# Layer 3 of a graph network on one core: rows fetched by a one-hot product in place of an indirect transfer

## The chip, the core and the metric

The kernel runs on one core of one Trainium2 chip, all in float32. Its time is device microseconds (us) of one execution, the median of several runs. Engines are named as in the profile: PE is TensorE (PEld its weight loads), DVE is VectorE, ACT is ScalarE, POOL is GpSimd, SP is SyncE; a q behind a name is the engine's sequencer, which also issues transfers.

## The reference, cut to what matters

Four graph layers work on 3125 nodes with 160 features (64 scalars, 32 vectors of three) and 103125 edges; the edges are sorted by their target node `dst`. Only layer 3 is touched:

```python
s, v = s @ W_nl0, einsum('nmi,mk->nki', v, W_nl1)
sh1 = SQRT3 * edge_attr / norm(edge_attr)
w0, w1, w2, w3, w4 = split(relu(edge_feature @ W_fc1) @ W_fc2, [64, 128, 160, 192])
xs, xv = s[dst], v[dst]
tp = concatenate([w0 * xs, w3 * dot(xv, sh1) / 3**.5,
                  (w1 * xs)[:, :, None] * sh1, w2 * xv, w4 * cross(xv, sh1) / 2**.5])
agg = segment_sum(tp, src, num_segments=N) / 32
```

So an edge reads the row of its sorted end `dst` and adds 480 numbers to the row of its unsorted end `src`. Linear layers and gates follow for each node.

## The kernel before, in words

The program runs phases one after the other, with a barrier of all engines between them: tables, layers 0 and 1 (`unit_pass`), `direction_phase` (L1994), layer 2, and layer 3 as `node_pre`, `edge_pass` and `node_post`. `node_pre` writes a table of 3200 rows of 224 numbers to DRAM (64 scalars, then five blocks of 32, the first two vector components being there twice).

`edge_pass` (L713) takes 103424 edges as 808 tiles of 128, four tiles to a group, 202 groups, two groups to a turn of the loop with buffers b = 0 and 1. For each group:

- SP loads the edge features, the directions (from `direction6`, which `direction_phase` wrote) and the `src` numbers spread over 128 partitions (L764 to L768).
- POOL gathers the 128 table rows of each tile by an indirect transfer (L790), four to a group, for the group after the next; and adds the finished messages of each tile to one of four accumulators `agg[t]` in DRAM by an indirect transfer that accumulates (L799), four to a group. It is one queue in program order: `gather(i + 1, b)`, then `scatter(i, b)`. A scatter into `agg[t]` waits until the one before it there has landed.
- PE makes the hidden layer (L940), the edge weights (L946, 224 columns for a tile) and, for each tile, the sums over edges with equal `src` (L953, 480 columns, with a 128 x 128 one-hot matrix `Sk`). Every float32 product shows as two MATMUL rows.
- DVE makes `Sk` (L840) and the flags for repeated rows (L845, L847), dot and cross products for the group (L857 to L864), then three products of weights and features for each tile (L871, L872, L875), and the row indices of the scatter (L890).
- ACT scales the gathered scalars by the directions (L907 to L910, five instructions for each tile of the next group) and copies each tile's sums out of PSUM (L915), which waits for the scatter that last read this copy's buffer `msg[t]`.

```python
def ahead_then_out(g, ni, nb):
    for t in range(TG):
        evacuate(g, t)
        scaled(ni, nb, t)
```

Of the kernel before, what the change touches and what calls it, by code (L numbers as in the profile page):

```python
# [5 lines left out]
F32 = mybir.dt.float32  # L6
I32 = mybir.dt.int32
# [705 lines left out]
def edge_pass(nc, T, D, S, L, meta, sh_dram, keys, attrT, wA_dram, wB_dram, table, agg, hid_func, hid_scale,  # L713
              cross, in_order):
# [5 lines left out]
    K2, H2 = wA_dram.shape  # L720
    H, W = wB_dram.shape
    HE = GE // 2
    width, msg_w = table.shape[1], agg[0].shape[1]
    names = ["w_loaded", "all_loaded", "all_step", "ones_ready", "index_ready", "in_free0", "in_free1", "in_loaded0", "in_loaded1", "s_ready",
             "hid_ready", "hid_done", "w_ready", "dve_step", "q_ready", "p_ready", "agg_ready", "msg_ready", "idx_ready"]
    with phase(nc, names) as s, ExitStack() as st:
        def sb(n, sh, dt=F32):
            return st.enter_context(nc.sbuf_tensor(f"{L}e_{n}", sh, dt))
        in_free = [s["in_free0"], s["in_free1"]]
        in_loaded = [s["in_loaded0"], s["in_loaded1"]]  # L730
        gathered, fetched = T["gathered"], T["gathered_count"]
        added, summed = T["added"], T["added_count"]
        wA, wB = sb("wA", [K2, H2]), sb("wB", [H2, W])
        at = [sb(f"at{b}", [K2, HE]) for b in range(2)]
        row = [sb(f"row{b}", [P, GE], I32) for b in range(2)]

        every = [sb(n, [P, S.tiles + 2 * TG], I32) for n in ("rows", "keys", "before")]
        keyf, spare = sb("keyf", [P, S.tiles]), sb("spare", [P, S.tiles])
        mi = [sb(f"mi{b}", [P, TG], I32) for b in range(2)]
        sh = [sb(f"sh{b}", [P, TG, 6]) for b in range(2)]  # L740
        G = [sb(f"G{b}", [P, TG, width]) for b in range(2)]
# [3 lines left out]
        rep = sb("rep", [P, TG])  # L745
        off = sb("off", [P, TG])
        junk = sb("junk", [P, P])
        idx = [sb(f"idx{b}", [P, TG], I32) for b in range(2)]
        Sk = [sb(f"S{b}", [P, TG, P]) for b in range(2)]
        prod = [sb(f"prod{t}", [P, msg_w]) for t in range(TG)]  # L750
        msg = [sb(f"msg{t}", [P, msg_w]) for t in range(TG)]
        HID = [T["bank"][0], T["bank"][1]]
        WPS = [T["bank"][n][:, 0:W] for n in (2, 3, 6, 7)]
        AGG = [T["bank"][4], T["bank"][5]]
        last = S.pairs - 1
        steps = (1 if in_order else 2 + TG) + (5 if cross else 3)
# [4 lines left out]
        with nc.Block() as block:  # L761
            @block.sync
            def _(sp):
                def load(i, b):  # L764
                    g = i * 2 + b
                    sp.dma_start(at[b][:, :], attrT[:, bass.ds(g * HE, HE)]).then_inc(in_loaded[b], 16)
                    sp.dma_start(sh[b][:, :, :], sh_dram[bass.ds(g * P, P), :].rearrange("p (t k) -> p t k", k=6)).then_inc(in_loaded[b], 16)
                    sp.dma_start(row[b][:, :], keys[:, bass.ds(g * GE, GE)].partition_broadcast(P)).then_inc(in_loaded[b], 16)  # L768
# [3 lines left out]
                for n, columns in enumerate(every):  # L772
                    sp.dma_start(columns[:, :], meta[n]).then_inc(s["all_loaded"], 16)
                load(0, 0)
                load(0, 1)
                with sp.Fori(1, S.pairs) as i:
                    for b in range(2):

                        sp.wait_ge(in_free[b], i)
                        sp.sem_inc(T["past"], 1)  # L780
                        load(i, b)

            @block.gpsimd
            def _(pool):
                def gather(i, b):

                    pool.wait_ge(s["index_ready"], i * 2 + b + 1)
                    pool.sem_inc(T["past"], 1)
                    for t in range(TG):
                        pool.indirect_dma_start(G[b][:, t, :], None, table, bass.IndirectOffsetOnAxis(mi[b][:, t:t + 1], 0)).then_inc(gathered[b], 16)  # L790

                def scatter(i, b):
                    g = i * 2 + b
# [7 lines left out]
                gather(0, 0)  # L801
                gather(0, 1)
                with pool.Fori(0, last) as i:
                    for b in range(2):
                        gather(i + 1, b)
                        scatter(i, b)
                scatter(last, 0)
                scatter(last, 1)
                for t in range(TG):
                    pool.wait_ge(added[t], summed + 16 * S.groups)  # L810

            @block.vector
            def _(dve):
                if not cross:

                    for t in range(TG):
                        nc.vector.memset(prod[t][:, X0:msg_w], 1.0).then_inc(s["ones_ready"], 1)
                c = Chain(dve, s["all_step"])
                dve.wait_ge(s["all_loaded"], 48)
                for b in range(2):  # L820
                    nc.vector.tensor_copy(mi[b][:, :], every[0][:, b * TG:(b + 1) * TG]).then_inc(s["index_ready"], 1)  # L821
                rows = S.tiles
                c.link(nc.vector.tensor_copy(keyf[:, :], every[1][:, 0:rows]))

                c.link(nc.vector.tensor_scalar(spare[:, :], keyf[:, :], -1.0, T["spare"][:, 0:1], ALU.mult, ALU.add))
                if in_order:

                    same = every[2].bitcast(F32)[:, 0:rows]
                    c.link(nc.vector.tensor_tensor(same, every[1][:, 0:rows], every[2][:, 0:rows], ALU.is_equal))
                    c.link(nc.vector.tensor_tensor(spare[:, :], spare[:, :], same, ALU.mult))  # L830
                    c.link(nc.vector.tensor_tensor(spare[:, :], spare[:, :], keyf[:, :], ALU.add))
                with dve.Fori(0, S.pairs) as i:
                    c = Chain(dve, s["dve_step"], 2 * steps, i)
                    for b in range(2):
                        g = i * 2 + b
                        key = keyf[:, bass.ds(g * TG, TG)]
                        dve.wait_ge(in_loaded[b], 48 * i + 48)

                        nc.vector.tensor_tensor(Sk[b][:, :, :], row[b][:, :].rearrange("p (t e) -> p t e", e=P),  # L840
                                                every[1][:, bass.ds(g * TG, TG)].unsqueeze(2).to_broadcast([P, TG, P]), ALU.is_equal).then_inc(s["s_ready"], 1)
                        if not in_order:
                            for t in range(TG):

                                c.link(nc.vector.scalar_tensor_tensor(junk[:, :], row[b][:, t * P:(t + 1) * P], keyf[:, bass.ds(g * TG + t, 1)], T["lower"][:, :],  # L845
                                                                      ALU.is_equal, ALU.mult, accum_out=rep[:, t:t + 1]))
                            c.link(nc.vector.scalar_tensor_tensor(off[:, :], rep[:, :], 0.5, spare[:, bass.ds(g * TG, TG)], ALU.is_gt, ALU.mult))  # L847

                        dve.wait_ge(gathered[b], fetched + 16 * TG * i + 16 * TG)
                        v = G[b][:, :, NS:width]  # L850

                        def direction(k):
                            return sh[b][:, :, k:k + 3].unsqueeze(3).to_broadcast([P, TG, 3, NV])

                        def three(x):
                            return x.rearrange("p t (k c) -> p t k c", c=NV)
                        c.link(nc.vector.tensor_tensor(three(t1[:, :, :]), three(v[:, :, 0:96]), direction(1), ALU.mult))  # L857
                        if cross:
                            nc.vector.tensor_tensor(three(t2[:, :, :]), three(v[:, :, NV:4 * NV]), direction(3), ALU.mult)
                        c.link(nc.vector.tensor_tensor(t1[:, :, 0:NV], t1[:, :, 0:NV], t1[:, :, NV:2 * NV], ALU.add))  # L860
                        c.link(nc.vector.tensor_tensor(Q[b][:, :, D0:B0], t1[:, :, 0:NV], t1[:, :, 2 * NV:3 * NV], ALU.add))
                        if cross:
                            c.link(nc.vector.tensor_tensor(three(t1[:, :, :]), three(v[:, :, 2 * NV:5 * NV]), direction(2), ALU.mult))
                            c.link(nc.vector.tensor_tensor(Q[b][:, :, X0:MSG], t2[:, :, :], t1[:, :, :], ALU.subtract))  # L864
# [30 lines left out]
            def _(act):  # L895
# [27 lines left out]
                for t in range(TG):  # L923
                    scaled(0, 0, t)
# [1451 lines left out]
```

## Time and profile before

| What | us |
|---|---|
| median of 3 runs (lowest, highest) | 10503.36 (10499.61, 10514.3) |
| the profiled execution | 10510.55 |
| its span, first to last instruction | 10508.8 |
| busy in the span: PE, DVE, POOL, ACT | 6373.7, 6675.3, 5894.3, 3415.5 |
| granted TensorE clock, mean over the span | 0.712 |

The profile is of one execution. A group of rows gives the busy time of one kind of instruction, the mean length of one and the idle time of its engine just ahead of it, with what ended that. A row of windows gives, for one stretch, the busy time and number of instructions of PE, PEld, DVE, ACT and POOL, then the granted TensorE clock as a share of its full level (1.00 is 2.4 GHz, 0.50 is 1.2 GHz), the busy share of the transfer engines and GB/s.

### The profile page before, as it was taken

What the parts mean: (1) busy time and instruction counts of PE and PEld (TensorE: products, weight loads), DVE (VectorE), ACT (ScalarE), POOL (GpSimd) and SP (SyncE); (2) the same over time, 40 slices, a digit from 0 to 9 for tenths busy, and PEclk for the clock granted to TensorE, in tenths of its full rate; (3) what the DMA queues carried; (4) which work ended last, traced back from release to release, by engine and by line L of the source; (5) the groups of instructions that cost most, each with busy time, mean ns of one, the idle gap of its engine ahead of it and who ended that gap; (6) DMA issues with size and microseconds to landing.
All of it is one profiled execution on the core that took longest, in us unless ns stands there. A gap on an engine that the chain in (4) does not pass through costs nothing. (4 is left out here: it accounts for less than half of the span.)

```text
span 10508.8 us, 191151 instructions
## 1 busy us (share of the span) xinstructions
PE 6373.7 (61%) x41678; PEld 4150.5 (39%) x41678; DVE 6675.3 (64%) x20210; ACT 3415.5 (33%) x11851; POOL 5894.3 (56%) x5392
## 2 busy tenths in 40 slices
PE   5777636777722677777777750334566666666664
PEld 2444433555521566666666640101222222222222
DVE  4777744666634788888888853454346666666664
ACT  1000011000000455555555530101135555555553
POOL 2777753777740556656555630002148888888883
PEclk6888866666655788888888875555567777777776
DMA  2555552444454333333333331554357787778876
GB/s 70 152 152 153 151 159 59 115 115 115 116 104 32 80 83 83 84 83 84 83 83 84 83 71 45 155 159 86 97 111 143 144 143 144 143 142 144 143 142 156
DMA packets 1104712, 1179.95 MB, mean 112 GB/s; under 512 B 336369, under 2 KB 940236, under 8 KB 1104278
## 3 DMA queue, kind: packets, MB, share of 16 engines
q0 software_dynamic: 341248, 645.24, 31.2%
q1 hardware_dynamic: 510934, 409.76, 13.8%
q10 hardware_dynamic: 252480, 124.41, 4.4%
q8 instruction: 16, 0.26, 0.0%
q14 instruction: 34, 0.28, 0.0%
HBM read 716.45 MB, written 465.60 MB: 112 GB/s over the span
## 5 line engine op out<-in xcount | busy, mean ns | idle before, releaser
L953 PE MATMUL psum<-L3e_prod,L3e_S 128*128 128x480 f32 x1616 | 1163.8, 842 | 937.6 <-ACT L3e_msg L915 891.6
L1261 POOL DMA_INDIRECT msg_Gs<-table_s,msg_mi x808 | 820.4, 1015 | 1158.9 <-DMA msg_y<-direction 972.6
L799 POOL DMA_INDIRECT agg<-L3e_msg,L3e_idx x808 | 1315.5, 1628 | 246.4 <-issue 212.9
L550 POOL DMA_INDIRECT L1u_G<-table_short,L1u_mi x912 | 895.1, 981 | 434.6 <-issue 253.0
L550 POOL DMA_INDIRECT L0u_G<-table_short,L0u_mi x912 | 901.0, 988 | 423.4 <-issue 243.0
L790 POOL DMA_INDIRECT L3e_G<-table,L3e_mi x808 | 800.4, 991 | 520.4 <-DVE L3e_mi L821 271.7
L1262 POOL DMA_INDIRECT msg_Gd<-table_d,msg_mi x808 | 842.3, 1042 | 273.7 <-issue 273.7
L953 PEld LDWEIGHTS psum<-L3e_prod,L3e_S 128*128 128x128 f32 x1616 | 382.6, 270 | 1425.0 <-issue 1283.9
L1537 PE MATMUL psum<-msg_wl,msg_RT 128*128 128x128 f32 (+1 forms) x4848 | 870.2, 328 | 58.3 <-ACT msg_RT L1438 54.1
L1537 PEld LDWEIGHTS psum<-msg_wl,msg_RT 128*128 128x128 f32 (+1 forms) x4848 | 804.5, 241 | 123.4 <-ACT msg_RT L1438 94.7
L915 ACT ACTIVATE L3e_msg<-psum 128x480 f32<-128x480 f32 x808 | 457.1, 566 | 1133.6 <-DMA agg<-L3e_msg,L3e_idx 1118.7
L909 ACT ACTIVATE L3e_Q<-L3e_G,L3e_sh 128x64 f32<-128x64 f32 x2424 | 657.8, 337 | 0.0
L1512 PE MATMUL psum<-ident,msg_xn 128*128 128x128 f32 x808 | 234.1, 387 | 587.4 <-DVE msg_xn L1297 583.9
L1526 PE MATMUL psum<-ident,msg_R 128*128 128x128 f32 (+1 forms) x2424 | 505.5, 327 | 73.9 <-DVE msg_R L1355 68.0
L1870 POOL DMA_INDIRECT tp_part<-partial,last_row x100 | 100.0, 1000 | 766.9 <-POOLq L73 607.9
L662 PE MATMUL psum<-L0u_wB,L0u_hidT 64*128 64x224 f32 x1824 | 284.3, 435 | 344.8 <-DVE L0u_prod L588 330.0
L662 PE MATMUL psum<-L1u_wB,L1u_hidT 64*128 64x192 f32 x1824 | 313.6, 480 | 295.6 <-DVE L1u_prod L590 286.7
L871 DVE TENSOR_TENSOR L3e_prod<-psum,L3e_Q 128x96 f32<-128x96 f32 x808 | 209.1, 259 | 424.8 <-ACT L3e_Q L910 255.0
L1823 PE MATMUL psum<-att_prod,att_S 128*32 128x168 f32 x1824 | 179.6, 484 | 418.8 <-DVE att_acc L1797 397.9
L628 ACT ACTIVATE L0u_hidT<-psum 128x256 f32<-128x256 f32 x228 | 87.6, 384 | 1042.6 <-PE psum L654 1025.8
L628 ACT ACTIVATE L1u_hidT<-psum 128x256 f32<-128x256 f32 x228 | 87.6, 384 | 1010.8 <-PE psum L654 998.1
L1526 PEld LDWEIGHTS psum<-ident,msg_R 128*128 128x128 f32 (+1 forms) x2424 | 327.0, 164 | 170.7 <-DVE msg_R L1355 153.4
(448 smaller groups left out, 16835.4 us busy)
## 6 DMA issues: line engine op xcount, KB each, us to landing
partial<-L0u_acc SPq DMA_DIRECT2D x228, 320.0 KB
values<-msg_V ACTq DMA_DIRECT2D x202, 320.0 KB
L3e_row<-in_src_row SPq DMA_DIRECT2D x202, 256.0 KB
partial_count<-L1u_acc SPq DMA_DIRECT2D x228, 226.0 KB
att_V<-values ACTq DMA_DIRECT2D x456, 80.0 KB, 2.3
att_V<-values SPq DMA_DIRECT2D x456, 80.0 KB, 2.4
msg_at<-in_attr SPq DMA_DIRECT2D x202, 130.0 KB
L3e_at<-in_pair SPq DMA_DIRECT2D x202, 128.0 KB
```

Of the source, the lines that this page charges most:

```text
L550: pool.indirect_dma_start(G[m][:, j, :], None, table, bass.IndirectOffsetOnAxis(mi[m][:, j:j + 1], 0)).then_inc(gathered[m], 16)
L662: nc.tensor.matmul(W2[b][:, 2 * h + q, 0:W], hidT[b][rows, q * P:(q + 1) * P], wB[rows, :], start=True, stop=True).then_inc(s["w_ready"], 1)
L790: pool.indirect_dma_start(G[b][:, t, :], None, table, bass.IndirectOffsetOnAxis(mi[b][:, t:t + 1], 0)).then_inc(gathered[b], 16)
L799: pool.indirect_dma_start(agg[t], bass.IndirectOffsetOnAxis(idx[b][:, t:t + 1], 0), msg[t][:, :], None, compute_op=ALU.add).then_inc(added ...
L909: nc.scalar.activation(q[:, B0 + NS * k:B0 + NS * (k + 1)], g[:, 0:NS], ACT.Copy, scale=e[:, k + 1:k + 2])
L915: nc.scalar.activation(msg[t][:, :], AGG[t % 2][:, 0:msg_w], ACT.Copy).then_inc(s["msg_ready"], 1)
L953: nc.tensor.matmul(AGG[t % 2][:, 0:msg_w], Sk[b][:, t, :], prod[t][:, :], start=True, stop=True).then_inc(s["agg_ready"], 1)
L1261: pool.indirect_dma_start(Gs[b][:, t, :], None, table_s, bass.IndirectOffsetOnAxis(mi[b][:, t:t + 1], 0)).then_inc(gathered[b], 16)
L1262: pool.indirect_dma_start(Gd[b][:, t, :], None, table_d, bass.IndirectOffsetOnAxis(mi[b][:, TG + t:TG + t + 1], 0)).then_inc(gathered[b], 16)
L1512: ins = nc.tensor.transpose(TB[:, t // 2 * P:(t // 2 + 1) * P], slots, T["ident"][:, :])
L1526: ins = nc.tensor.transpose(RB[q][0:n, k * P:(k + 1) * P], R[q][:, k * P:k * P + n], T["ident"][:, :])
L1537: ins = nc.tensor.matmul(UB[q][:, lo:hi], RT[q][0:n, k * P:(k + 1) * P], wl[0:n, k, :], start=(k != 1), stop=(k != 0))
```

## The change

`edge_pass` is replaced by `pair_tables` and `pair_pass`. A pair is a tile of 128 edges together with a run of 128 nodes in which some of its edges have their `dst`. As the edges are sorted by `dst`, 808 tiles and 25 runs give at most 832 pairs: 208 groups of four, 104 turns of the loop. An edge outside the pair's run gets zeros. `pair_tables` works out once, on the chip, each pair's tile and run and its transposed edge data (seven indirect gathers of 2 KB rows), and the directions, kept in SBUF.

In `pair_pass` the whole node table lies in SBUF (`X`). DVE makes a second one-hot matrix `ST` (node of the run by edge), and PE multiplies it with the run's rows of `X` (`rows_of_nodes`), into PSUM (`G4`). POOL is left with the scatters. ACT copies `G4` to `Q` (two instructions for a group), DVE multiplies the scalars by two sets of weights at once (`products`), and ACT multiplies one of the results by the three directions (`spread`, twelve instructions for a group). `direction6` and its half of `direction_phase` go. Cut to its core:

```diff
-def edge_pass(nc, T, D, S, L, meta, sh_dram, keys, attrT, wA_dram, wB_dram, table, agg, hid_func, hid_scale, cross, in_order):
+class Pairs:
+        step = 2 * TG
+        self.count = -(-(S.tiles + S.node_tiles - 1) // step) * step
+def pair_tables(nc, T, D, S, V):
...
+                for c in range(V.chunks):
+                    pool.indirect_dma_start(meta[:, c, :], None, D["meta3"], bass.IndirectOffsetOnAxis(at[:, c:c + 1], 0)).then_inc(T["few_in"], 16)
...
+def pair_pass(nc, T, D, S, V, L, attrT, wA_dram, wB_dram, table, agg):
...
+        W4 = T["psum"][:, 2 * 512:4 * 512].rearrange("p (t c) -> p t c", c=256)
+        G4 = T["psum"][:, 6 * 512:8 * 512].rearrange("p (t c) -> p t c", c=256)
...
             def _(sp):
+                def load(g, b):
+                    _, tiles = nc.values_load_multi_w_load_instructions(T["pair_tile"][0:1, bass.ds(g * TG, TG)], engines=[mybir.EngineType.SP], min_val=0, max_val=S.tiles - 1)
+                    for j, t in enumerate(tiles):
+                        h, q = j // 2, j % 2
+                        sp.dma_start(row[b][:, j, :], D["rows2"][bass.ds(t, 1), :].partition_broadcast(P)).then_inc(row_in[b], 16)
+                        sp.dma_start(at[b][h * K:(h + 1) * K, q * P:(q + 1) * P], attrT[bass.ds(t, 1), :, :].rearrange("o k e -> (o k) e")).then_inc(at_in[b], 16)
...
+                sp.dma_start(X[:, :, :], table.rearrange("(t p) f -> p t f", p=P)).then_inc(s["x_loaded"], 16)
+                with sp.Fori(1, V.doubles) as i:
+                    for b in range(2):
+                        sp.wait_ge(row_free[b], i)
+                        sp.wait_ge(s["hid_ready"], i * 2 + b - 1)
+                        load(i * 2 + b, b)
             def _(pool):
-                        pool.indirect_dma_start(G[b][:, t, :], None, table, bass.IndirectOffsetOnAxis(mi[b][:, t:t + 1], 0)).then_inc(gathered[b], 16)
...
             def _(dve):
+                def select(c, g, i, b):
+                    dve.wait_ge(row_in[b], 16 * TG * i + 16 * TG)
+                    c.link(nc.vector.tensor_tensor(ST[b][:, :, :], row[b][:, :, P:2 * P],
+                                                   T["pair_id"][:, bass.ds(g * TG, TG)].unsqueeze(2).to_broadcast([P, TG, P]), ALU.is_equal))
+                    dve.sem_inc(s["st_ready"], 1)
+                def same(c, g, b):
+                    c.link(nc.vector.tensor_tensor(Sk[b][:, :, :], row[b][:, :, 0:P],
+                                                   T["pair_key_i"][:, bass.ds(g * TG, TG)].unsqueeze(2).to_broadcast([P, TG, P]), ALU.is_equal))
+                    c.link(nc.vector.tensor_tensor(junk[:, :, :], Sk[b][:, :, :], T["lower"][:, :].unsqueeze(1).to_broadcast([P, TG, P]), ALU.mult))
+                    c.link(nc.vector.reduce_sum(rep[:, :], junk[:, :, :], AX.X))
+                    c.link(nc.vector.scalar_tensor_tensor(off[b][:, :], rep[:, :], 0.5, T["pair_spare"][:, bass.ds(g * TG, TG)], ALU.is_gt, ALU.mult))
+                def prepare(c, g, b):
+                    dve.wait_ge(s["x_ready"], tile(g, TG))
+                    dve.wait_ge(s["copied"], g + 1)
+                    v = G4[:, :, NS:width]
...
+                def products(g, b, h):
+                    dve.wait_ge(s["w_ready"], tile(g, 2 * h + 2))
+                    nc.vector.tensor_tensor(p[:, :, 0:2 * NS].rearrange("p t (k c) -> p t k c", c=NS), w[:, :, 0:2 * NS].rearrange("p t (k c) -> p t k c", c=NS),
+                                            q[:, :, A0:D0].unsqueeze(2).to_broadcast([P, 2, 2, NS]), ALU.mult).then_inc(s["u_ready"], 1)
+                    nc.vector.tensor_tensor(p[:, :, NS + D0:NS + B0], w[:, :, 2 * NS:2 * NS + NV], q[:, :, D0:B0], ALU.mult)
+                    for j in range(2):
...
+                def group(c, i, b, more=True):
+                    prepare(c, g, b)
+                    select(c, g + 1, ni, nb)
+                    products(g, b, 0)
+                    index(c, g, b)
+                    products(g, b, 1)
+                    dve.wait_ge(s["agg_ready"], tile(g, 0))
+                    same(c, g + 1, nb)
             def _(act):
-                    nc.scalar.activation(q[:, A0:D0], g[:, 0:NS], ACT.Copy, scale=e[:, 0:1])
-                    for k in range(3):
-                        nc.scalar.activation(q[:, B0 + NS * k:B0 + NS * (k + 1)], g[:, 0:NS], ACT.Copy, scale=e[:, k + 1:k + 2])
-                    nc.scalar.activation(q[:, C0:X0], g[:, NS:FEAT], ACT.Copy, scale=e[:, 0:1]).then_inc(s["q_ready"], 1)
+                def copies(g, b):
+                    act.wait_ge(s["x_ready"], tile(g, TG))
+                    act.wait_ge(s["p_ready"], 2 * g - 2)
+                    nc.scalar.activation(Q[b][:, :, A0:D0], G4[:, :, 0:NS], ACT.Copy)
+                    nc.scalar.activation(Q[b][:, :, C0:X0], G4[:, :, NS:FEAT], ACT.Copy).then_inc(s["copied"], 1)
+                def spread(g, h):
+                    act.wait_ge(s["u_ready"], g * 2 + h + 1)
+                    for t in (2 * h, 2 * h + 1):
+                        for k in range(3):
+                            ins = nc.scalar.activation(prod[:, t, NS + B0 + NS * k:NS + B0 + NS * (k + 1)], prod[:, t, 0:NS], ACT.Copy,
+                                                       scale=T["pair_y"][:, k, bass.ds(tile(g, t), 1)])
+                        ins.then_inc(s["b_ready"], 1)
+                def group(i, b, more=True):
+                    spread(g, 0)
+                    hidden(g + 1, nb)
+                    copies(g + 1, nb)
+                    evacuate(g, 0)
+                    evacuate(g, 1)
+                    spread(g, 1)
+                    evacuate(g, 2)
+                    evacuate(g, 3)
             def _(pe):
+                def rows_of_nodes(g, b, first=False):
+                    _, nodes = nc.values_load_multi_w_load_instructions(T["pair_nodes"][0:1, bass.ds(g * TG, TG)], engines=[mybir.EngineType.PE], min_val=0, max_val=S.node_tiles - 1)
+                    pe.wait_ge(s["st_ready"], g + 1)
+                    pe.wait_ge(s["turned_out"], g)
+                    pe.wait_ge(s["copied"], g)
+                    for t, n in enumerate(nodes):
+                        nc.tensor.matmul(G4[:, t, 0:width], ST[b][:, t, :], X[:, bass.ds(n, 1), :].rearrange("p o f -> p (o f)"), start=True, stop=True).then_inc(s["x_ready"], 1)
                 def sums(g, b, t):
                     pe.wait_ge(s["s_ready"], g + 1)
-                    pe.wait_ge(s["p_ready"], tile(g, t) + 1)
+                    pe.wait_ge(s["p_ready"], g * 2 + t // 2 + 1)
+                    pe.wait_ge(s["b_ready"], tile(g, t) + 1)
                     pe.wait_ge(s["msg_ready"], tile(g, max(t - 1, 0)))
+                def group(i, b):
+                    hidden(g + 1, ni, nb)
+                    rows_of_nodes(g + 1, nb)
+                    for h in range(2):
+                        sums(g, b, 2 * h)
+                        sums(g, b, 2 * h + 1)
+                        weights(g + 1, nb, h)
...
-def direction_phase(nc, D, S, direction6, direction5):
+def direction_phase(nc, D, S, direction5):
...
-                sp.dma_start(direction6.rearrange("(g p) c -> p g c", p=P), y6[:, :, :].rearrange("p (g t) k -> p g (t k)", t=TG)).then_inc(s["stored"], 16)
```

`turned_out` is raised by `prepare` once it has read `G4` for the last time.

## Rows read from the trace of the kernel before

**Rows 1.** The page, busy time of each engine over the whole span.

```profile
PE 6373.7 (61%) x41678; PEld 4150.5 (39%) x41678; DVE 6675.3 (64%) x20210; ACT 3415.5 (33%) x11851; POOL 5894.3 (56%) x5392
```

**Rows 2.** Windows: the loop of layer 3, first to last scatter.

```profile
7751.00:10343.00 2592.00, 1656.30 (x3612) 634.11 (x3608) 1673.72 (x6017) 1457.50 (x5013) 2102.99 (x1605) 0.72 0.80 143
```

**Rows 3.** Groups by line and form in layer 3, POOL alone.

```profile
L799 POOL DMA_INDIRECT agg<-L3e_msg,L3e_idx x808 | 1315.5, 1628 | 246.4 <-issue 212.9 <-ACT L3e_msg L915 30.8 <-DVE L3e_mi L882 2.4
L790 POOL DMA_INDIRECT L3e_G<-table,L3e_mi x808 | 800.4, 991 | 520.4 <-DVE L3e_mi L821 271.7 <-issue 205.1 <-ACT L3e_msg L915 40.5
```

**Rows 4.** L799, the scatters: ns min/median/max, starts, landing.

```profile
L799 POOL DMA_INDIRECT agg<-L3e_msg,L3e_idx x808: 1552/1611/2102, 7751.3 to 10342.5; - x162
...
DMA to landing us min/median/max: 4.7/5.5/7.7
```

**Rows 5.** Groups by line and form, DVE, in layer 3 and layer 2.

```profile
L840 DVE TENSOR_TENSOR L3e_S<-L3e_row,L3e_keys 128x512 f32<-128x512 int32 x202 | 140.4, 695 | 106.6 <-DVE L3e_idx L890 106.2 <-DVE L3e_spare L825 0.4
L857 DVE TENSOR_TENSOR L3e_t<-L3e_G,L3e_sh 128x384 f32<-128x384 f32 x202 | 112.9, 559 | 20.4 <-DMA L3e_G<-table,L3e_mi 3.0
L872 DVE TENSOR_TENSOR L3e_prod<-psum,L3e_Q 128x192 f32<-128x192 f32 x808 | 280.9, 348 | 0.0
...
L1294 DVE TENSOR_REDUCE msg_rstd<-msg_sq 128x8 f32<-128x512 f32 x201 | 137.9, 686 | 182.8 <-ACT msg_sq L1424 182.6
```

**Rows 6.** Timeline of PE and ACT in layer 3: start, us taken, instructions merged.

```profile
7743.87 3.57 PE L953 MATMUL psum<-L3e_prod,L3e_S 128*128 128x480 f32 x4 [5.96 <-DVE L3e_prod L875]
...
9001.28 0.98 PE L940 MATMUL psum<-L3e_at,L3e_wA 128*128 128x256 f32 x2
...
9002.04 0.81 ACT L909 ACTIVATE L3e_Q<-L3e_G,L3e_sh 128x64 f32<-128x64 f32 x3
...
9002.10 1.79 PE L953 MATMUL psum<-L3e_prod,L3e_S 128*128 128x480 f32 x4
...
9003.82 0.65 PE L946 MATMUL psum<-L3e_wB,L3e_hidT 64*128 64x224 f32 x4
...
9012.80 1.12 PE L946 MATMUL psum<-L3e_wB,L3e_hidT 64*128 64x224 f32 x4
```

**Rows 7.** Groups by line and form in layer 3, ACT alone.

```profile
L915 ACT ACTIVATE L3e_msg<-psum 128x480 f32<-128x480 f32 x808 | 457.1, 566 | 1133.6 <-DMA agg<-L3e_msg,L3e_idx 1118.7 <-PE psum L953 8.7
L910 ACT ACTIVATE L3e_Q<-L3e_G,L3e_sh 128x96 f32<-128x96 f32 x808 | 293.6, 363 | 0.0
```

**Rows 8.** Windows: three stretches of one group of layer 3.

```profile
9004.50:9008.50 4.00, 0.00 (x0) 0.00 (x0) 3.23 (x12) 0.68 (x2) 3.45 (x2) 1.00 1.03 181
9008.90:9018.00 9.10, 8.19 (x14) 2.68 (x12) 4.77 (x17) 6.32 (x22) 7.21 (x7) 0.50 0.70 118
9018.10:9022.60 4.50, 2.20 (x7) 0.65 (x6) 3.34 (x13) 1.50 (x6) 3.89 (x3) 0.88 1.10 188
```

**Rows 9.** Sequencers in layers 0 to 2, numbers fetched into registers: ns min/median/max.

```profile
L510 SPq FUSED_REGOPS  x1352: 65/152/183, 195.3 to 2888.2; - x194
...
L1734 SPq TENSOR_LOAD <-unit_tile x114: 294/307/527, 6601.1 to 7188.1; - x114
```

**Rows 10.** SP's sequencer in layer 0, transfers with an address from a register.

```profile
L512 SPq DMA_DIRECT2D L0u_at<-in_tile x456: 443/483/817, 196.1 to 1357.2; - x152
```

**Rows 11.** Timeline of the table phase at the program's start.

```profile
11.52 0.34 SPq L334 DMA_DIRECT2D ut_end_i<-in_end_col  x1
...
68.40 0.34 SPq L164 DMA_DIRECT2D L0pre_w<-in_L_pre  x1
```

**Rows 12.** Timeline of the direction phase and the next phase's first transfer.

```profile
3164.60 10.25 DVE L2021 RECIPROCAL dir_sq<-dir_sq 128x1616 f32<-128x1616 f32 x1 [2.40 <-ACT dir_sq L2031]
...
3184.21 0.43 SPq L2007 DMA_DIRECT2D direction<-dir_y  x1
...
3249.08 0.36 SPq L164 DMA_DIRECT2D L2pre_w<-in_L_pre  x1
```

**Rows 13.** Timeline: first transfer of the pass of layer 3.

```profile
7724.23 0.36 SPq L769 DMA_DIRECT2D L3e_wA<-in_L_fc  x1
```

More of the change, by code:

```diff
@@ new lines, in pair_pass, with sb @@
+def pair_pass(nc, T, D, S, V, L, attrT, wA_dram, wB_dram, table, agg):
+    K2, H2 = wA_dram.shape
+    K = K2 // 2
+    H, W = wB_dram.shape
+    HE = 2 * P
+    width = table.shape[1]
+    names = ["w_loaded", "x_loaded", "at_in0", "at_in1", "row_in0", "row_in1", "row_free0", "row_free1", "st_ready", "s_ready", "x_ready", "turned_out", "copied", "b_ready",
+             "hid_ready", "hid_done", "w_ready", "first_step", "dve_step", "u_ready", "p_ready", "agg_ready", "msg_ready", "idx_ready"]
+    with phase(nc, names) as s, ExitStack() as st:
+        def sb(n, sh, dt=F32):
+            return st.enter_context(nc.sbuf_tensor(f"{L}p_{n}", sh, dt))
+        at_in, row_in, row_free = ([s[f"{n}{b}"] for b in range(2)] for n in ("at_in", "row_in", "row_free"))
@@ L732, in edge_pass @@
         added, summed = T["added"], T["added_count"]
         wA, wB = sb("wA", [K2, H2]), sb("wB", [H2, W])
+        X = sb("X", [P, S.node_tiles, width])
         at = [sb(f"at{b}", [K2, HE]) for b in range(2)]
[L735 to L739, printed above, removed]
@@ L740, in edge_pass @@
-        sh = [sb(f"sh{b}", [P, TG, 6]) for b in range(2)]
-        G = [sb(f"G{b}", [P, TG, width]) for b in range(2)]
+        row = [sb(f"row{b}", [P, TG, 2 * P], I32) for b in range(2)]
         Q = [sb(f"Q{b}", [P, TG, MSG]) for b in range(2)]
@@ L812, in _ @@
             @block.vector
             def _(dve):
[L814 to L831, printed above, removed]
@@ L832, in _, with three @@
-                with dve.Fori(0, S.pairs) as i:
+                def three(x):
+                    return x.rearrange("p t (k c) -> p t k c", c=NV)
+                def select(c, g, i, b):
[3 more added lines that the diff above has]
+                    dve.sem_inc(s["st_ready"], 1)
@@ L833, in _ @@
+                c = Chain(dve, s["first_step"])
+                select(c, 0, 0, 0)
+                same(c, 0, 0)
+                with dve.Fori(0, last) as i:
                     c = Chain(dve, s["dve_step"], 2 * steps, i)
                     for b in range(2):
[L835 to L847, printed above, removed]
@@ L886, in _ @@
[L886 to L891 removed]
+                        group(c, i, b)
                     c.end()
+                c = Chain(dve, s["dve_step"], 2 * steps, last)
@@ L894, in _ @@
+                group(c, last, 0)
+                group(c, last, 1, more=False)
             @block.scalar
@@ L922, in _ @@
                 hidden(0, 0)
-                for t in range(TG):
-                    scaled(0, 0, t)
+                act.wait_ge(s["x_ready"], TG)
+                nc.scalar.activation(Q[0][:, :, A0:D0], G4[:, :, 0:NS], ACT.Copy)
+                nc.scalar.activation(Q[0][:, :, C0:X0], G4[:, :, NS:FEAT], ACT.Copy).then_inc(s["copied"], 1)
                 with act.Fori(0, last) as i:
                     for b in range(2):
-                        hidden(i * 2 + b + 1, 1 - b)
-                        ahead_then_out(i * 2 + b, i + b, 1 - b)
@@ L929, in _, with hidden @@
-                hidden(2 * last + 1, 1)
-                ahead_then_out(2 * last, last, 1)
-                for t in range(TG):
-                    evacuate(2 * last + 1, t)
+                        group(i, b)
+                group(last, 0)
+                group(last, 1, more=False)
             @block.tensor
             def _(pe):
-                def hidden(i, b):
-                    pe.wait_ge(in_loaded[b], 48 * i + 48)
+                def hidden(g, i, b):
+                    pe.wait_ge(at_in[b], 16 * TG * i + 16 * TG)
@@ L961, in _ @@
+                pe.wait_ge(s["w_loaded"], 48)
+                pe.wait_ge(s["x_loaded"], 16)
+                hidden(0, 0, 0)
+                rows_of_nodes(0, 0, first=True)
+                for h in range(2):
+                    weights(0, 0, h)
                 with pe.Fori(0, last) as i:
                     for b in range(2):
-                        hidden(i + b, 1 - b)
-                        for q in range(TG // 2):
-                            sums(i * 2 + b, b, 2 * q)
-                            sums(i * 2 + b, b, 2 * q + 1)
-                            weights(i * 2 + b + 1, 1 - b, q)
@@ L968, in _ @@
-                hidden(last, 1)
-                for q in range(TG // 2):
-                    sums(2 * last, 0, 2 * q)
-                    sums(2 * last, 0, 2 * q + 1)
-                    weights(2 * last + 1, 1, q)
+                        group(i, b)
+                group(last, 0)
                 for t in range(TG):
                     sums(2 * last + 1, 1, t)
-        T["gathered_count"] += 16 * TG * S.pairs
-        T["added_count"] += 16 * S.groups
+        T["added_count"] += 16 * V.groups
```

312 lines of the change are left out of this document (179 added, 133 removed).

## The prediction, made before the changed kernel was run

> **What bounds the kernel now.** I read the page first: no engine is busy for two thirds of the span [rows 1], so the stages have different limits and the one stage that changes has to be read by itself. The windows come next: from the first to the last scatter of layer 3, POOL is the busiest engine, with 2103 of 2592 us, ahead of DVE's 1674 and PE's 1656 [rows 2]. The groups by line say more than that share. A scatter takes 1.628 us and 246.4 / 808 = 0.305 us pass ahead of each, mostly "issue"; a gather takes 0.991 us, and (520.4 - 271.7) / 808 = 0.31 us pass ahead of it once the one long wait at the start is taken off [rows 3]. Four of each make 4 x 1.933 + 4 x 1.30 = 12.9 us. The scatters run from 7751.3 to 10342.5 us [rows 4], which is 2591.2 us for 807 / 4 = 201.75 groups, or 12.84 us each. So POOL has no slack: its queue, not its busy share, paces the loop. ACT's 1118.7 us of waiting ahead of L915 for a scatter to land [rows 7] is the same thing seen from behind, as a scatter stands in the queue behind four gathers.
>
> **Removed from POOL.** The four gathers go: 5.2 us of a group. What stays is 7.7 us. POOL alone would then let the loop run 40% faster, so the question is what is late next.
>
> **DVE in the new order.** Its rows are a fixed part and the elements: 0.348 us for 192 and 0.559 for 384, so 0.42 for 256, 0.28 for 128, 0.21 for 64 and some 0.14 for four [rows 5]. Per group: `prepare` 4 x 0.56 + 2 x 0.28 = 2.80; `select`, 512 elements as L840, 0.70; `products` 2 x (0.42 + 0.21 + 2 x 0.35) = 2.66; `index` 0.14; `same` 0.70 + 0.70 + 0.69 (the reduction, as L1294) + 0.14 = 2.23. Sum 8.5, with some 0.2 for operations that wait for the one before: 8.7 us. The operands' place costs nothing here: a row that reads PSUM (L872) fits the same line as one that does not.
>
> **PE.** Back to back, two sums took 1.79 us at the full clock and 3.57 at the low one, two tiles' weights 0.65 and 1.12, the hidden layer 0.98 at the low one and so some 0.49 at the full one [rows 6]. A gather by product has 224 columns where a sum has 480: an estimate of 0.895 x 224 / 480 = 0.42 us from these rows, 1.7 for four. The trace has no register fetch on PE. On other sequencers one fetch of the numbers took 0.31 us, and arithmetic of 0.15 us came 1352 / 456 = 3 times for two numbers [rows 9], which makes 0.31 + 6 x 0.15 = 1.2 us for four; the hidden layer hides 0.4 of it, so I take 0.8 (bounds 0, when PE waits for `select` anyway, and 1.2).
>
> PE runs in program order, and one hole in it can't be filled: the third sum waits for `spread(g, 1)`, which on ACT stands behind `evacuate(g, 1)`, which waits for the second sum. That hole is 0.57 for the evacuation [rows 7], 0.81 for three scaled copies [rows 6] and some 0.3 for signals, 1.7 us, beside which the first weights run. The ring at the full clock: 0.49 + 0.8 + 1.7 + 1.79 + 1.7 + 1.79 + 0.65 = 8.9 us. At the low clock: 0.98 + 0.3 + 3.3 + 3.57 + 1.7 + 3.57 + 1.12 = 14.5 us. Between them, with c the mean granted clock, it is near 3.2 + 5.7 / c.
>
> **ACT and SP.** ACT has twelve scaled copies, 4 x 0.81 = 3.2, four evacuations, 2.3, the hidden layer 0.4, and two copies out of PSUM, 0.45 and 0.52 between the 96 and 480 elements of rows 7: 6.9 us. It hides beside DVE, except for the part counted in the hole. SP issues eight transfers in place of three; at 0.48 us each with an address from a register [rows 10] and 1.2 us of fetching, that is 5 us. They start when `same` frees `row[b]` and are wanted a group and a half later, so they are hidden; if the loop fell under 6 us they would not be. DVE's `prepare` now waits for PE and for ACT's copies, with all of DVE queued behind it, but both have run a group ahead, right after `select`.
>
 The ring is then 9.4 us, above DVE's 8.7: PE paces, DVE closely behind.
>
> **The sum.** 208 groups, or 831 / 4 = 207.75 between the first and the last scatter: 207.75 x 9.4 = 1953 us in place of 2591. Outside the loop, `pair_tables` is like the table phase at the start, which took 68.40 - 11.52 = 57 us [rows 11]; I take 55 (35 to 75). The pass starts with 2.87 MB of table at some 143 GB/s [rows 2], 20 us, and a first group: some 35 us to the first scatter, where it is 7751.3 - 7724.2 = 27 now [rows 4, 13], +8 (0 to 20). `direction_phase` halves a reciprocal of 10.25 us, loses half of the 9.4 us after it and one of two stores that hold the next phase back for 65 us [rows 12]: -40 (-20 to -55). The profiled execution took 10510.55 us: 10510.55 - 2591 + 1953 + 55 + 8 - 40 = 9895. The median stands 7 us under that execution, so 9888 us.
>
> **A port that DVE and POOL share.** Scatters took from 1.552 to 2.102 us with a median of 1.611 [rows 4], and DVE was busy for 65% of that time; the mean of 1.628 is the price in the sum. The Trainium skill, "SBUF — State Buffer", section "SBUF: two separate sides", says that some DVE instructions lock a port which GpSimd needs, and that the one that comes second is blocked until the first is done. The trace agrees in that some scatters are longer by up to 0.5 us; by this rule, with DVE busy nearly all the time, it would bear on every scatter, which would make the sum 9936 in place of 9888.
>
> **The rivals.**
>
> 1. The clock does not improve. The holes come from four engines that wait for each other, and each slip makes them longer; c stays at 0.72, the ring is 11.1 us, 207.75 x 11.1 = 2306, and the time 10241 us. For it: no stretch of this loop holds 1.00 for long. Against it: the 4.0 us hole behind that is today's queue of gathers. Chance 0.14.
> 2. Scatters pace it. If each took the longest of today, 4 x (2.102 + 0.305) = 9.6 us for a group and 9936 us. A landing of 5.5 us, at most 7.7 today [rows 4], with 0.57 and 0.3 us around it, fits in 9.4 us and does not pace it. For it: DVE will be busier. Against it: the median. Chance 0.06.
> 3. Slower. PE has 13 us of work for a group at 1.2 GHz; if the clock stays at that level all through, the ring is 14.5 us, the loop 3012 us, and the time 10947 us. The place is the chain of sums and gathers on PE. It decides from 2591 - 23 = 2568 us for the loop, 12.36 us for a group, which is c below 0.62. Rows 8 show the low level held for 9.1 us though PE was busy for 8.19 of them, which speaks for it; a return to 1.00 after that speaks against. Chance 0.10.
> 4. That the gathers stay paced as before is excluded, since no gather is left on POOL in the loop.
>
> **How the numbers follow.** The forecast (8.7 to 10.2 us for a group) has 0.70 and gives 9888 us. The range starts at DVE's bound, 8.6 us with the low ends outside the loop, 9710, and takes in rival 1 with a little for the high ends, 10270; above it lies rival 3. A measurement of this kernel tells about 0.2%, some 20 us, from no change. The forecast and rivals 1 and 2 are all faster, 0.90 together, of which I give 0.02 to the narrow strip of no change: faster 0.88, same 0.02, slower 0.10.
>
> **What would show it.** Right: no POOL gather in the loop; scatters 1.93 us apart at the closest, with POOL idle for some 1.7 us in a group while it waits for L915's successor; DVE busy for over 85% of the loop; a granted clock over 0.85; PE's longest idle time ahead of the third sum, ended by the scaled copies; the span of the loop near 1950 us. Wrong: DVE idle for over 2 us ahead of `prepare`, a clock near 0.7 (rival 1) or 0.5 (rival 3), scatters of 2 us with little idle time between them (rival 2), or a wait for the `row` transfers, which I costed at nothing.

## The result, and the profile after

The changed kernel takes 9991.45 us (median; 9973.36 to 9996.18) beside 10508.83 us for the kernel before: the ratio is 0.9504, with an interval of 0.9488 to 0.9521. Its profiled execution took 9991.28 us (span 9989.5), 519.3 us less than that of before, and nearly its own median.

The loop of layer 3 stands first again, in the view by windows (columns: stretch; its us; busy us of PE, weight loads, DVE, ACT and POOL; granted clock; share of the DMA engines; GB/s):

```profile
7795.00:9824.00 2029.00, 1681.94 (x5373) 980.55 (x5372) 1609.40 (x4133) 1263.60 (x3938) 1315.41 (x832) 0.96 0.91 167
```

Against [rows 2] POOL has fallen from 2103 to 1315 us and the clock has risen from 0.72 to 0.96. The scatters, from the view of their line, answer to [rows 4]:

```profile
L912 POOL DMA_INDIRECT agg<-L3p_msg,L3p_idx x832: 1552/1553/2042, 7795.1 to 9823.8; - x167
...
DMA to landing us min/median/max: 4.8/6.9/8.0
```

The loop takes 9823.8 - 7795.1 = 2028.7 us, so 2028.7 / 207.75 = 9.77 us for a group, where 12.84 stood and 9.4 was forecast. DVE, with 1609 of 2029 us, is not even the busiest engine. The groups of its operations in the loop (busy us, mean ns | idle time just ahead of them, and what ended it) say more than that share:

```profile
L962 DVE TENSOR_TENSOR L3p_prod<-psum,L3p_Q 128x256 f32<-128x256 f32 x414 | 175.9, 425 | 75.4 <-DVE L3p_ST L928 44.3 <-PE psum L1071 0.7 <-DVE L3p_idx L974 0.3
L928 DVE TENSOR_TENSOR L3p_ST<-L3p_row,pair_id 128x512 f32<-128x512 int32 x206 | 142.6, 692 | 50.9 <-DVE L3p_Q L956 50.9
L938 DVE TENSOR_TENSOR L3p_junk<-L3p_S,lower 128x512 f32<-128x512 f32 x206 | 142.6, 692 | 49.4 <-DVE L3p_S L934 49.4
...
L956 DVE TENSOR_TENSOR L3p_Q<-L3p_t 128x384 f32<-128x384 f32 x207 | 115.6, 558 | 30.5
L954 DVE TENSOR_TENSOR L3p_t<-psum,pair_y 128x384 f32<-128x384 f32 x207 | 115.4, 558 | 29.9
L951 DVE TENSOR_TENSOR L3p_t<-psum,pair_y 128x384 f32<-128x384 f32 x206 | 114.9, 558 | 29.9
L950 DVE TENSOR_TENSOR L3p_t<-psum,pair_y 128x384 f32<-128x384 f32 x206 | 114.9, 558 | 106.5 <-DVE L3p_off L940 100.2 <-ACT L3p_Q L1012 6.2
```

Where the view names what ended an idle time, it is DVE itself (245 us in all), but for 7 us in the whole loop; the other 160 us, most of them pauses of some 0.15 us ahead of one operation, it puts down to nobody. In each group DVE works for 1609.4 / 207.75 = 7.75 us and stands idle for 2.02, nearly always without another engine to wait for. The others wait for it, as the view of the waits in the loop shows (total us, times, longest):

```profile
ACT L3p_prod L1019 <- DVE L3p_prod L962: 461.8, 205, 3.3
...
PE psum L1065 <- DVEq L930: 182.2, 155, 1.8
```

L930 is the line in which DVE signals that the selection is ready. Outside the loop, SP's timeline (start, us) gives the starts of the stages:

```profile
3142.09 0.85 SPq L2130 DMA_DIRECT2D dir_v<-in_attr  x1
...
3217.70 0.36 SPq L164 DMA_DIRECT2D L2pre_w<-in_L_pre  x1
...
7699.17 0.36 SPq L749 DMA_DIRECT2D pt_end_i<-in_end_col  x1
7759.95 0.37 SPq L888 DMA_DIRECT2D L3p_row<-in_rows  x1
```

The direction phase holds the next phase back until 75.6 us after its first transfer (before: from 3136.33, SP's first transfer of the phase, to 3249.08 [rows 12], 112.75 us). `pair_tables` takes 60.8 us. From the pass's first transfer to its first scatter are 35.2 us (27.1 before). So the terms are -562.5 for the loop, +60.8, +8.1 and -37.2, in sum -530.8 us; the other stages add 11.5 us. 10.6 of those are the message stage (2801.1 us from its first to its last instruction before, 2811.7 after), whose code is unchanged and which took between 2804.3 and 2821.1 us in the profiled executions below. As all eleven lie above the one execution of before, that need not be scatter alone; these runs do not settle it.

### The profile page after: what moved, and what is told of

It is laid out like the page before. It is cut to its first block and busy times, and to the rows that moved or that the text cites. A ratio compares the mean times of both kernels' runs of the same rounds, so it can differ in the third digit from the quotient of the medians.

```text
span 9989.5 us, 202595 instructions
## 1 busy us (share of the span) xinstructions
PE 6448.2 (65%) x43513; PEld 4536.5 (45%) x43514; DVE 6630.9 (66%) x18340; ACT 3220.4 (32%) x10775; POOL 5093.1 (51%) x4618
## 5 line engine op out<-in xcount | busy, mean ns | idle before, releaser
L912 POOL DMA_INDIRECT agg<-L3p_msg,L3p_idx x832 | 1316.8, 1583 | 778.7 <-ACT L3p_msg L1026 589.7
L1079 PE MATMUL psum<-L3p_prod,L3p_S 128*128 128x480 f32 x1664 | 776.1, 590 | 160.8 <-ACT L3p_prod L1019 160.4
L1019 ACT ACTIVATE L3p_prod<-L3p_prod,pair_y 128x64 f32<-128x64 f32 x2496 | 638.5, 336 | 468.3 <-DVE L3p_prod L962 466.9
L1026 ACT ACTIVATE L3p_msg<-psum 128x480 f32<-128x480 f32 x832 | 471.0, 570 | 245.7 <-PE psum L1079 157.2
L1065 PE MATMUL psum<-L3p_X,L3p_ST 128*128 x1664 | 419.4, 401 | 188.4 <-DVEq L930 185.9
L1079 PEld LDWEIGHTS psum<-L3p_prod,L3p_S 128*128 128x128 f32 x1664 | 302.6, 194 | 420.3 <-ACT L3p_prod L1019 367.7
L1065 PEld LDWEIGHTS psum<-L3p_X,L3p_ST 128*128 128x128 f32 x1664 | 338.7, 213 | 269.3 <-issue 258.4
L1071 PE MATMUL psum<-L3p_wB,L3p_hidT 64*128 64x224 f32 x1664 | 433.6, 382 | 0.0
L628 ACT ACTIVATE L0u_hidT<-psum 128x256 f32<-128x256 f32 x228 | 87.6, 384 | 1046.3 <-PE psum L654 1037.4
L1071 PEld LDWEIGHTS psum<-L3p_wB,L3p_hidT 64*128 64x128 f32 x1664 | 283.8, 190 | 304.0 <-issue 301.1
```

The lines of the kernel that those rows point to most:

```text
L912: pool.indirect_dma_start(agg[t], bass.IndirectOffsetOnAxis(idx[b][:, t:t + 1], 0), msg[t][:, :], None, compute_op=ALU.add).then_inc(added ...
L1019: ins = nc.scalar.activation(prod[:, t, NS + B0 + NS * k:NS + B0 + NS * (k + 1)], prod[:, t, 0:NS], ACT.Copy, scale=T["pair_y"][:, k, bass ...
L1026: nc.scalar.activation(msg[t][:, :], AGG[t % 2][:, 0:MSG], ACT.Copy).then_inc(s["msg_ready"], 1)
L1065: nc.tensor.matmul(G4[:, t, 0:width], ST[b][:, t, :], X[:, bass.ds(n, 1), :].rearrange("p o f -> p (o f)"), start=True, stop=True).then_in ...
L1071: nc.tensor.matmul(W4[:, 2 * h + q, 0:W], hidT[b][rows, q * P:(q + 1) * P], wB[rows, :], start=True, stop=True).then_inc(s["w_ready"], 1)
L1079: nc.tensor.matmul(AGG[t % 2][:, 0:MSG], Sk[b][:, t, :], prod[:, t, NS:NS + MSG], start=True, stop=True).then_inc(s["agg_ready"], 1)
```

## The experiments

The theory was: DVE's own chain paces the loop, its operations and its waits for its own last result. The rival was the step of the prediction: PE's ring paces, and DVE's pauses are slack. Times of a group are the first to the last scatter of each profile, divided by 207.75. All edits are to the changed kernel unless another is named. In short (clock and share of the DMA engines by the window of each loop):

| kernel | us | us a group | clock | DMA share |
|---|---|---|---|---|
| changed kernel | 9991.45 | 9.77 | 0.96 | 0.91 |
| e1_links | 9862.54 | 9.18 | 0.96 | 0.96 |
| e2_no_repeats | 9840.88 | 9.07 | 0.96 | 0.96 |
| e3_extra_compare | 10092.87 | 10.29 | 0.97 | 0.86 |
| e4_fixed_nodes | 9990.53 | 9.78 | 0.95 | 0.91 |
| e5_links_half_rows | 9835.1 | 8.99 | 0.97 | 0.91 |
| e6_links_order | 9746.76 | 8.61 | 1.00 | 1.00 |
| e7_half_rows | 9997.34 | 9.78 | 0.96 | 0.84 |
| e8_links_order_half | 9702.03 | 8.45 | 1.00 | 0.95 |
| e9_order_alone | 10002.98 | 9.83 | 0.95 | 0.90 |
| e10_directions_back | 10026.8 | 9.78 | 0.95 | 0.91 |

**Waits of DVE for itself taken away (e1_links).**

```diff
 select:
-    c.link(nc.vector.tensor_tensor(ST[b], ...))
-    dve.sem_inc(s["st_ready"], 1)
+    nc.vector.tensor_tensor(ST[b], ...).then_inc(s["st_ready"], 1)
 prepare:
-    t1 = v*y1 (link); t2 = v*y3; t1 += (link); Q = (link); t1 = v*y2 (link); sem_inc turned_out; Q = t2 - t1 (link)
+    t1 = v*y1; t2 = v*y3; t3 = v*y2 (raises turned_out); t1 +=; Q = t2 - t3; Q = ...
```

The cut is shortened by hand. The signals of `same` and `index` ride on their operations likewise, and SP waits for `s_ready` in place of `row_free`.

> Same computation; on DVE, waits for its own last result are taken away or filled with independent work (signals ride on the operations, the third product of prepare goes to a buffer of its own). The profile of the changed kernel has a loop of 2028.7 us, 9.77 us for a group, and 9991.3 us in all. Theory (DVE's own chain of operations and waits for itself paces the loop): of some 440 us that DVE stands idle ahead of its own operations, about 285 us can go, 1.4 us for a group; the loop falls to 8.4 us a group (9707 us in all), or stops at the ring of PE as I forecast it, 9.1 us (9852 us). Rival (PE's ring paces, DVE's pauses are slack): no change, 9991 us within 20.

Measured: 9862.54 us, ratio 0.9375 (0.9360 to 0.9391); 9.18 us a group. DVE's timeline of `prepare`, first in the changed kernel, then here (start, us taken):

```profile
8911.50 0.56 DVE L951 TENSOR_TENSOR L3p_t<-psum,pair_y 128x384 f32<-128x384 f32 x1
8911.98 0.28 DVE L952 TENSOR_TENSOR L3p_t<-L3p_t 128x128 f32<-128x128 f32 x1
8912.30 0.29 DVE L953 TENSOR_TENSOR L3p_Q<-L3p_t 128x128 f32<-128x128 f32 x1
8912.73 0.56 DVE L954 TENSOR_TENSOR L3p_t<-psum,pair_y 128x384 f32<-128x384 f32 x1
8913.43 0.56 DVE L956 TENSOR_TENSOR L3p_Q<-L3p_t 128x384 f32<-128x384 f32 x1
8914.24 0.69 DVE L928 TENSOR_TENSOR L3p_ST<-L3p_row,pair_id 128x512 f32<-128x512 int32 x1 [0.25 <-DVE L3p_Q L956]
```

```profile
8902.08 0.55 DVE L949 TENSOR_TENSOR L3p_t<-psum,pair_y 128x384 f32<-128x384 f32 x1
8902.55 0.55 DVE L950 TENSOR_TENSOR L3p_t<-psum,pair_y 128x384 f32<-128x384 f32 x1
8903.01 0.28 DVE L952 TENSOR_TENSOR L3p_t<-L3p_t 128x128 f32<-128x128 f32 x1
8903.21 0.55 DVE L954 TENSOR_TENSOR L3p_Q<-L3p_t 128x384 f32<-128x384 f32 x1
8903.68 0.28 DVE L956 TENSOR_TENSOR L3p_Q<-L3p_t 128x128 f32<-128x128 f32 x1
8903.88 0.69 DVE L928 TENSOR_TENSOR L3p_ST<-L3p_row,pair_id 128x512 f32<-128x512 int32 x1
```

Without a wait an operation of 0.55 us begins 0.47 us after the one before it, since the two overlap; with a wait for its result it begins after 0.70 (L954 to L956), and after 0.81 where a second wait stands between as well (L956 to L928). The same six operations span 3.43 us in the first and 2.49 in the second. Now DVE does wait for others, PE for the scaled copies, and ACT's evacuations for scatters to land (84.0 us in the changed kernel), in the waits of this loop:

```profile
ACT L3p_msg L1026 <- DMA agg<-L3p_msg,L3p_idx: 264.8, 234, 3.2
DVE L3p_idx L974 <- ACT L3p_msg L1026: 251.0, 166, 3.7
PE psum L1079 <- ACT L3p_prod L1019: 231.7, 215, 3.0
```

So the rival falls, and the loop has stopped at another bound, at 9.18 us. The ring as forecast, 3.2 + 5.7 / c, gives 9.14 at the clock of this loop's window, 0.96; that this ring is the bound is argued from the closeness and not shown:

```profile
7792.00:9698.00 1906.00, 1657.01 (x5373) 971.69 (x5372) 1504.96 (x4135) 1276.03 (x3937) 1345.14 (x831) 0.96 0.96 177
```

**Less and more work on DVE (e2_no_repeats, e3_extra_compare), no register fetch on PE (e4_fixed_nodes).**

```diff
 e2, same:
-    c.link(nc.vector.tensor_tensor(junk, Sk[b], lower, ALU.mult))
-    c.link(nc.vector.reduce_sum(rep, junk, AX.X))
 e3, select:
+    nc.vector.tensor_tensor(extra, row[b][:, :, P:2 * P], pair_id, ALU.is_equal)
 e4, rows_of_nodes:
-    _, nodes = nc.values_load_multi_w_load_instructions(...)
-        nc.tensor.matmul(G4[:, t], ST[b][:, t, :], X[:, bass.ds(n, 1), :])
+        nc.tensor.matmul(G4[:, t], ST[b][:, t, :], X[:, t:t + 1, :])
```

> Leaves out the test for repeated targets in a tile (the product with the lower triangle and its reduction); every row is scattered to a spare row. DVE has 1.38 us of work and some 0.3 us of waits less in a group. Theory (DVE paces): 8.1 us a group and 9645 us, or 9.1 us and 9852 us if PE's ring as forecast stops it. Rival (PE's ring paces): 9991 us within 20.

> One comparison of 512 elements more on DVE in every group, into a buffer that nobody reads. Theory (DVE paces): 0.66 us more in a group, 10.43 us, 10130 us in all. Rival (PE's ring paces, DVE has slack): under 0.1 us, at most 10010 us.

> PE fetches no register: each gather reads one fixed node tile (the choice of the node run is left out). Theory (DVE paces): no change, 9991 us within 20. Rival (PE's ring paces, the fetch is in it): 0.8 us less in a group, 8.97 us, 9825 us.

Measured, one run each: 9.07, 10.29 and 9.78 us a group. With 1.38 us of work less, DVE lets the loop run to within 0.11 us of where e1 stopped, from another side. An operation of 0.70 us more costs 0.52, somewhat under the expected 0.66: DVE's busy time grows by 0.61 us a group, as the operation overlaps its neighbour, and its idle time shrinks by 0.08, as it covers part of the wait that stood ahead of the first product. L962's 75.4 us of idle time in the rows above are 30.4 here, in the same groups of e3 (L964), and 30.2 stand ahead of the new operation (L931):

```profile
L964 DVE TENSOR_TENSOR L3p_prod<-psum,L3p_Q 128x256 f32<-128x256 f32 x414 | 173.6, 419 | 30.4 <-DVE L3p_idx L976 0.3
L931 DVE TENSOR_TENSOR L3p_extra<-L3p_row,pair_id 128x512 f32<-128x512 int32 x206 | 144.2, 700 | 30.2 <-DVE L3p_ST L928 0.2
```

The register fetch on PE, which I had put at 0.8 us in the ring, costs nothing while DVE paces.

**The order alone, and the order without the waits (e9_order_alone, e6_links_order).** The hole that I had named, PE's third sum behind the scaled copies behind an evacuation, is taken out by an order of work:

```diff
 ACT, group:
     evacuate(g, 0)
-    evacuate(g, 1)
     spread(g, 1)
+    evacuate(g, 1)
 DVE, group:
     products(g, b, 0)
-    index(c, g, b)
     products(g, b, 1)
+    index(c, g, b)
```

> The changed kernel with the new order alone (scaled copies of the second half between the first and second evacuation, the index behind both halves' products), and all of DVE's waits for itself kept. Theory (DVE's chain paces at 9.77 us a group; the hole ahead of PE's third sum does not decide): no change, 9991 us within 25. Rival (the hole in PE's order paces, as I forecast): 0.57 us less in a group, 9873 us.

> On the same kernel, same computation: ACT makes the second half's scaled copies between the first and the second evacuation, and DVE the index behind both halves' products. Theory (DMA engines are the next bound): a group can fall from 9.18 to no less than 8.8 us, so 9863 us falls by at most 75 us, more likely by under 30. Rival (ring of PE and ACT): the hole ahead of the third sum is 0.57 us shorter, 8.6 us a group, 9745 us.

Measured: alone 10002.98 us, ratio 0.9509 (0.9493 to 0.9525), 9.83 us a group: no change. On top of e1, 9746.76 us, ratio 0.9265 (0.9250 to 0.9281), 8.61 us a group. So the new order is worth 9.18 - 8.61 = 0.57 us a group, as much as the one evacuation [rows 7] that I had priced, but only once DVE's waits are gone. How much of it is the copies' place, how much the index's, and how much the clock, which rose to 1.00, was not told apart. My theory for e6 was the other one, that the DMA engines were next, with at most 75 us to gain; it fell, as the gain was 116 us. e6 is the fastest full version, 2.5% under the changed kernel. Its window, and the longest of its waits:

```profile
7788.00:9576.00 1788.00, 1653.85 (x5373) 913.40 (x5372) 1510.61 (x4135) 1235.20 (x3935) 1331.91 (x831) 1.00 1.00 189
...
ACT L3p_msg L1026 <- DMA agg<-L3p_msg,L3p_idx: 462.0, 383, 3.8
```

**The DMA engines (e7_half_rows on the changed kernel, e5_links_half_rows on e1, e8_links_order_half on e6).**

```diff
-    sp.dma_start(row[b][:, j, :], D["rows2"][bass.ds(t, 1), :]...)
+    sp.dma_start(row[b][:, j, 0:P], D["rows2"][bass.ds(t, 1), 0:P]...)
 select:
-    row[b][:, :, P:2 * P]
+    row[b][:, :, 0:P]
```

> The changed kernel itself with half of each broadcast row left out as above. Theory (DVE's own chain paces it at 9.77 us a group, with the DMA engines at 0.91 behind it): no change, 9991 us within 25. Rival (the DMA engines, or the late landing of scatters under their load, pace the changed kernel already): 0.5 us less in a group, 9890 us.

> On the kernel with the waits taken away (9862.5 us, 9.18 us for a group, DMA engines busy 0.96 of the loop): only half of each broadcast row is loaded, 64 KB in place of 128, and the selection reads the sources in place of the targets (leaves out the choice of the right node). Theory (the DMA engines are the next bound, 0.96 x 9.18 = 8.8 us of a group, some 2 us of it these rows): a group falls by 0.5 to 0.8 us to 8.4 to 8.7 us, 9760 to 9700 us in all. Rival (the ring of PE and ACT with the landing of scatters paces): no change, 9863 us within 25.

> Waits taken away, new order of ACT and DVE, and half of each row left out, all together. Theory (DMA engines next, then DVE's chain of 8.4 us): 8.4 us a group, 9700 us, whatever each does alone. If PE's ring is the floor: 8.6 to 9.1 us, 9745 to 9850 us.

Measured, one run each: 9.78, 8.99 and 8.45 us a group. The DMA share falls by 0.05 to 0.07 each time, as in e7, whose clock and engines else stay as they were:

```profile
7797.00:9828.00 2031.00, 1684.66 (x5376) 982.91 (x5375) 1608.59 (x4134) 1262.17 (x3939) 1312.23 (x831) 0.96 0.84 140
```

The changed kernel does not feel its DMA engines, though they are busy for 0.91 x 9.77 = 8.9 us of a group. e1 gains 27 us and e6 45 us from lighter rows. e5's 27 us are near what single runs can tell, but its loop is shorter by 9.18 - 8.99 = 0.19 us a group too; my theory had 0.5 to 0.8 there, so it missed, and the DMA engines were not e1's main bound. e8 came out as expected, 8.45 us for 8.4. In e6, with a share of 1.00, lighter rows still gain, so these engines are part of its bound. What holds e8, at a share of 0.95, was not settled; the first place to look is the landing of scatters, for which ACT's evacuations wait 451.9 us there and 462.0 in e6, longer than any other wait of these loops. No run took that wait away by itself.

**The direction phase of before put back (e10_directions_back).** It works out and stores the second table again, which nobody reads.

```diff
-def direction_phase(nc, D, S, direction5):
+def direction_phase(nc, D, S, direction6, direction5):
```

> The changed kernel with the direction phase of before put back (the second table of directions is worked out and stored again, though nothing reads it). If that part of the change is worth what the stages' starts show (112.8 us before, 75.7 after): 37 us more, 10028 us. Rival (the stage only moves its wait elsewhere, and the message stage gives it back): under 20 us more.

Measured: 10026.8 us, ratio 0.9535 (0.9519 to 0.9551), 35 us more than the changed kernel, and the next phase's first transfer comes 3245.16 - 3133.50 = 111.7 us after this one's. The step is worth what the starts of the stages say, and nothing later gives it back.

## Why the prediction was right, and where a step failed

The sign, the range and the chain of reasons up to POOL held: the queue of POOL went from the bound to slack, and the loop moved to its next limit. Which limit that is was forecast wrongly. 9991 us stand against a forecast of 9888. The 103 us are: loop 2029 for 1953, +76; `pair_tables` 60.8 for 55, +6; startup, 0; direction phase -37 for -40, +3; the median, which I had put 7 us under the execution and which is equal to it, +7; other stages +11.

That the number came this near is in part luck: the step below had DVE's bound too low, and a clock that was put too low (0.92 for 0.96) raised PE's ring to 9.4 us. At the measured clock the forecast's own formula gives 9.14 us a group and some 9834 us in all, 157 us under the result. The low end of the range does not follow from its terms either: 8.6 us a group with the low ends outside the loop makes 9679 us, not 9710; the result lies above both.

**The step that failed** is the last clause of DVE's sum: "Sum 8.5, with some 0.2 for operations that wait for the one before: 8.7 us." The durations were right: the busy times of its operations' groups add up to 8.4 us a group. But a chain is not a sum of durations. Where operations don't wait, DVE overlaps them, so that those 8.4 us fill 7.75; and each wait for the last result costs the overlap and a pause, and DVE's idle time came to 2.02 us a group. On top of the durations, as the prediction counts, the term was 0.2 for what measured 9.77 - 8.4 = 1.4 us, and DVE's bound 8.7 for 9.77. The Trainium skill, "VectorE: DVE Perf Modes", section "The DRAIN you can't avoid", reports eight copies that took the same time with a semaphore behind each as with one behind the last. That is so of the signals here: in e1 the operation of L950 raises one and the next begins 0.46 us after it, and L949 raises none and is followed after 0.47. It is the waits for the result that cost, 0.59 us a group and more (e1).

**PE paces, DVE closely behind**: wrong way round. The ring's formula came near once DVE was relieved: e1 and e2 stop at 9.18 and 9.07 us, where it gives 9.14. That is no proof of its terms. One of them, the register fetch of 0.8 us, was not on the path while DVE paced (e4), and in the ring itself it wasn't tried. For e6, at its clock of 1.00 and without the 0.57 of the hole, the formula gives 8.33 us for a measured 8.61; there the landing of scatters, which the prediction took to fit beside a loop of 9.4 us, is the longest wait.

**The clock** was put at 0.92 and came out at 0.96, so rivals 1 and 3 did not happen. **Rival 2** didn't either: the scatters' median fell from 1.611 us [rows 4] to 1.553, with DVE busy for 0.79 of the loop.

**The marks**: no gather on POOL and a clock over 0.85 came as forecast; DVE over 85% busy (it was 79%) and a loop near 1950 us did not. PE's longest idle time was to stand ahead of the third sum: it stands ahead of the gather by product (182.2 us, ended by DVE's selection, beside 160.4 ahead of the sums). POOL's idle time in waiting for the evacuations was to be 1.7 us a group and is 2.5 (589.7 us, less one wait of 65.2). None of the signs of being wrong came: ahead of `prepare` DVE is idle for 106.5 us, 0.5 in a group, and no wait for the `row` transfers shows. DVE at 79% looked like slack by share and was none: the missing 21% were the pauses in its own chain.

**What I didn't cost at all** are the DMA engines. It made no difference to the changed kernel (e7), but it does to the version that comes after it.

## What to carry to other kernels

When work moves to an engine that will pace the loop, price its chain by the start of one operation to the start of the next, from rows with and without a wait between, and not by durations: here a wait for the own last result cost about 0.2 us, and DVE's idle time came to 2 us in a group of 9.77. Put independent work into such waits and let operations carry the signals, before looking at other engines. A hole on another engine can be worth nothing until the pacing one is relieved, so test two such edits together as well as each alone: here the order alone gave nothing, the waits alone 129 us and both 245.

## What the runs showed of the hardware that was not expected

How long a scatter takes depends on the DVE operation that runs when it begins. POOL's timeline in the changed kernel, with the DVE operations above beside it:

```profile
8912.72 1.55 POOL L912 DMA_INDIRECT agg<-L3p_msg,L3p_idx  x1 [0.30 <-issue]
8914.57 1.79 POOL L912 DMA_INDIRECT agg<-L3p_msg,L3p_idx  x1 [0.30 <-issue]
```

The first began together with L954, which reads PSUM. The second began while L928 ran, with both inputs in SBUF (8914.24 to 8914.93), 0.36 us before its end, and it took 0.24 us more. Counted over the trace by the operation that ran when a scatter began: of 123 that began during L928, L934 or L956, all with two inputs in SBUF, 109 took over 1.6 us, with a mean of 1.75 for the 123; of the other 709, 5 did, all during L952, which has two inputs in SBUF as well. Where 0.17 us or more of L928, L934 or L956 was left, the scatter took as long as what was left and 1.43 to 1.45 us more, in 110 of 112 cases; the other two began within 0.04 us of the operation's start and took 1.55. The Trainium skill, "SBUF — State Buffer", section "SBUF: two separate sides", tells of a port pair that such a DVE operation and GpSimd take in turns, the one that starts first for its whole length, and the trace agrees with it.

What the prediction missed is that the change feeds much of DVE's work from PSUM. By the same count 413 of 808 scatters began during an operation with two inputs in SBUF before, and 144 of 832 after. This is only part of why their mean went from 1.628 us [rows 3] to 1.583: scatters that began while DVE ran nothing took 1.60 us on average before and 1.55 after, and the cause of that stays open.
